# In the prologue ScalarE takes the next ctx tile's magnitude before it lays the turned tile

### What does this kernel compute?

```python
def quant_dequant_weight_128x128(w):           # w is ctx, E=4, N=K=1024, BLK=128
    wb = w.reshape(E, N // BLK, BLK, K // BLK, BLK)
    amax = jnp.max(jnp.abs(wb), axis=(2, 4), keepdims=True)
    safe = jnp.maximum(amax, W_EPS)
    q = (wb * (FP8_MAX / safe)).astype(jnp.float8_e4m3fn)
    return (q.astype(jnp.float32) * (safe / FP8_MAX)).reshape(E, N, K)
...
xq = quant_dequant_act_1x128(layernorm(x))
wq = quant_dequant_weight_128x128(ctx)
x = x + tanh(g_xattn[0]) * einsum('emk,enk->emn', xq, wq)
x = x + tanh(g_ffn[0]) * ffn(layernorm(x))     # top-k rows, attention, gated MLP
```

### What does the change do?

Step r of ACT lays the high part of ctx tile r+8 and takes the magnitude of ctx tile r+9. For r < -2 (`FIRST_X`), which is tiles 0 to 5, the laying now comes after the magnitude; from r = -2 on the order stays. Each instruction and each wait is the same as before.

```diff
                         act.activation(mag[:, :], xq[i][:, :], ACT.Abs, scale=ROUND).then_inc(S["x_magnitude"], 1)
-                    if is_tile(r + 8):
+                    if is_tile(r + 8) and r >= FIRST_X:
                         lay(r + 8, c_shi, w_hi, "w_hi_ready")
                     keep_row(r, 0)
...
                         act.activation(mag[:, :], c_slot(c)[:, :], ACT.Abs, scale=ROUND).then_inc(S["c_magnitude"], 1)
+                    if is_tile(r + 8) and r < FIRST_X:
+                        lay(r + 8, c_shi, w_hi, "w_hi_ready")
                     if is_tile(r + 2):
                         t, i, n = r + 2, (r + 2) % 2, (r + 2) // GROUP
```

### What did one profiled run look like?

One profiled execution on the slowest core, in us unless ns is written; L12 is line 12 of the kernel. 1 busy time (PEld: TensorE's weight loads), 2 busy tenths in 40 slices (PEclk: granted clock), 3 DMA queues, 4 the chain that ended last, 5 costly groups with the idle time before them and its releaser, 6 DMA issues. The chain is left out here.

```text
span 1561.9 us, 19234 instructions
## 1 busy us (share of the span) xinstructions
PE 1363.7 (87%) x6486; PEld 1111.3 (71%) x6487; DVE 1005.6 (64%) x1406; ACT 700.6 (45%) x1226; POOL 687.1 (44%) x514
## 2 busy tenths in 40 slices
PE   1168989898898836999999989999999999999997
PEld 0056777776687624777777778888888888888886
DVE  6789999999888867776667734245656156235412
ACT  2467887888867663444433433233332122222210
POOL 3247767767754323222222224433434444344442
PEclk9999999999999968999999999999999999999999
DMA  3546666655442242111111134223233332323321
GB/s 148 175 157 223 213 217 225 214 198 199 160 151 100 89 163 68 54 55 54 54 54 54 54 122 122 81 81 107 81 107 89 99 102 86 107 82 106 100 88 54
DMA packets 179709, 183.26 MB, mean 117 GB/s; under 512 B 6040, under 2 KB 153536, under 8 KB 179648
## 3 DMA queue, kind: packets, MB, share of 16 engines
q1 hardware_dynamic: 177344, 174.11, 34.3%
q0 software_dynamic: 2304, 8.39, 1.5%
HBM read 146.82 MB, written 35.65 MB: 117 GB/s over the span
## 5 line engine op out<-in xcount | busy, mean ns | idle before, releaser
L626 POOL TENSOR_TENSOR w_rest<-w_staged,w_top 128x2048 fp32r<-128x2048 f32 x72 | 331.7, 4607 | 571.9 <-ACT w_top L622 571.9
L590 PE MATMUL ps_o<-w_hi,a_hi 128*128 128x512 f32 x512 | 212.4, 415 | 43.0 <-issue 42.9
L622 ACT ACTIVATE w_top<-w_staged 128x2048 fp32r<-128x2048 f32 x72 | 137.9, 1915 | 247.5 <-PE ps_d L1522 124.0
L590 PE MATMUL ps_o<-w_hi,a_lo 128*128 128x512 f32 x512 | 204.8, 400 | 0.0
L590 PE MATMUL ps_o<-w_lo,a_hi 128*128 128x512 f32 x512 | 204.8, 400 | 0.0
L1495 DVE TENSOR_TENSOR o_lo<-act_t,o_hi 128x512 f32 x32 | 142.9, 4464 | 36.3 <-ACT o_hi L1439 36.3
L590 PEld LDWEIGHTS ps_o<-w_hi,a_hi 128*128 128x128 f32 x512 | 99.3, 194 | 72.0 <-issue 54.0
L590 PEld LDWEIGHTS ps_o<-w_hi,a_lo 128*128 128x128 f32 x512 | 99.1, 193 | 21.5
L1185 PE MATMUL ps_proj<-h_hi,w_top 128*128 128x512 f32 x256 | 107.4, 420 | 6.1 <-DVE w_rot L1107 5.8
L590 PEld LDWEIGHTS ps_o<-w_lo,a_hi 128*128 128x128 f32 x512 | 99.1, 194 | 17.8
L1502 DVE TENSOR_TENSOR x_t<-x_t,ps_d 128x512 f32 x32 | 22.0, 687 | 133.3 <-PE ps_d L1522 133.3
(11 more groups left out here) (298 smaller groups left out, 3164.8 us busy)
## 6 DMA issues: line engine op xcount, KB each, us to landing
x_ahead<-in_x_dram SPq DMA_DIRECT2D x32, 512.0 KB, 3.3
x_ring<-in_x_dram SPq DMA_DIRECT2D x32, 512.0 KB, 3.2
hidden_dram<-hid SPq DMA_DIRECT2D x32, 512.0 KB, 3.5
out_dram<-x SPq DMA_DIRECT2D x32, 512.0 KB, 2.7
w_staged<-in_L_ffn_w_gate_dram SPq DMA_DIRECT2D x32, 512.0 KB, 4.0
w_staged<-in_L_ffn_w_up_dram SPq DMA_DIRECT2D x32, 512.0 KB, 5.0
w_staged<-in_L_ffn_w_down_dram SPq DMA_DIRECT2D x32, 512.0 KB, 4.1
c_ahead<-in_ctx_dram SPq DMA_DIRECT2D x26, 512.0 KB, 3.3
```

The costliest lines, as they stand in the source:

```text
L590: last = pe.matmul(ps_o[i][:, cols], left[i][:, k, :], right[w][:, k, cols], start=n % (3 * KB) == 0, stop=n % (3 * KB) == 3 * KB - 1)
L622: act.activation(self.hi[slot][:, :, :], self.staged[slot][:, :, :], ACT.Copy).then_inc(self.hi_ready, 1)
L626: pool.tensor_tensor(self.lo[slot][:, :, :], self.staged[slot][:, :, :], self.hi[slot][:, :, :].bitcast(F32), ALU.subtract).then_inc(self. ...
```

### How long did it take before?

| | before |
|---|---|
| time, median of 3 | 1564.75 us (1563.79 to 1565.22) |
| the profiled execution | 1563.61 us, span 1561.9 us |
| PE busy | 1363.7 us (87%) |
| DVE busy | 1005.6 us (64%) |
| ACT busy | 700.6 us (45%) |
| POOL busy | 687.1 us (44%) |
| PE's part of the chain that ended last | 38% |
| first four slices of 39 us, busy tenths of PE | 1, 1, 6, 8 |
| the same of DVE | 6, 7, 8, 9 |
| DMA in these slices | 148, 175, 157, 223 GB/s |

### What happened to the run time?

Change in run time: -0.96%.

| | before | after |
|---|---|---|
| time, median | 1564.57 us (4 runs, 1563.79 to 1565.22) | 1549.71 us (4 runs, 1547.86 to 1550.85) |
| ratio, 95% interval | | 0.9904 (0.9887 to 0.9921) |
| the profiled execution, its span | 1563.61 us, 1561.9 us | 1550.52 us, 1548.8 us |
| first product starts | 95.56 us | 82.78 us |
| PE busy | 1363.7 us | 1364.7 us |

The account below looks back on a forecast made before the run. Bound by a PE, ACT and DVE chain ahead of the first product, DVE waiting last for the magnitude, then by PE. Idle 16.1 less 1.2 us for x_ahead gives 14.9; 1564.75 - 14.9 = 1549.8 us, range 1546.5 to 1555.

Parts of the forecast that it names:

- DVE waits last, for the magnitude, and the waits go: Ahead of the first product: DVE's idle before its first rounding pass, released by ACT's magnitude, goes in six turns, 16.1 us.
- The laying starts no later, since it waits for PE: ACT's high-part laying in the six turns: still waits for PE's turn, and ends before DVE has done both passes.
- What comes back: 0.4 us for x_ahead in each of three turns, 1.2 us: Shorter turns: DVE waits for the load of x_ahead, estimated 0.4 us in each of three, 1.2 us given back.
- The gain carries to the end: From r = -2 on: order unchanged, PE starts products earlier by the whole gain and stays the busy engine, 14.9 us.
- The sum of 14.9 us: Whole kernel: 16.1 us of idle less 1.2 us coming back, 14.9 us faster, 1549.8 us.
- The strongest way to the other side: Six turns: DVE ends up waiting for ACT's laying, 1.1 us each, 6.6 us slower, 1571 us; chance of slower 0.02.

### Why was the prediction right in time and sign, and wrong in one term?

The main cause of the measured 14.9 us is the order of two pieces of work on ACT. A turn is the time from one ctx tile to the next ahead of the first product. Before, the magnitude of the next ctx tile (1.1 us) stood behind the laying of the high part of the turned one (2.18 us), and DVE, which needs the magnitude for its rounding passes, waited for it in each of six turns, 16.1 us in all. Now the magnitude is done while DVE lays the low part of the tile before. Measured from DVE's second pass on tile 0, the first product starts 13.4 us earlier in the first profile of the change (65.65 against 79.05 us) and 14.3 us earlier in a second.

- **DVE waits last, for the magnitude, and the waits go.** Right. The prediction summed six idles to 16.1 us; all went. Together with 0.74 us for the load of the next x tile (x_ahead), DVE's idle before was 16.9 us, and 0.65 us is left; 0.40 us for the turned scales, twice, is the same in both and not counted. Two tests bear the cause out. With the old order and a laying made 1.1 us shorter (one ACT instruction with one block's scale in place of eight), the waits shrank by 0.8 to 1.2 us each and the kernel took 5.2 us less; with the new order the same shortening left the time as it was (0.9910 of before, against 0.9909 without the shortening). With the new order for tiles 0 to 2 alone the first product came 9.0 us earlier and the kernel took 8.4 us less, and DVE's waits for the magnitude in the other turns stayed at 2.03, 1.49 and 2.96 us.
- **The laying starts no later, since it waits for PE.** Right in five of the six turns: ACT idled 1.2 to 2.5 us for PE, with the magnitude done or with nothing to do, and laid straight after PE's turn. For tile 0 the magnitude ended at 21.09 us, 0.06 us after PE's turn at 21.03 us, so nothing was lost there either. The prediction added that the laying ends before DVE has done both rounding passes. That missed in one turn: for tile 1 it ended at 29.81 us and DVE's second pass at 28.93 us, at no cost, as DVE needed the high part only at 30.19 us.
- **What comes back: 0.4 us for x_ahead in each of three turns, 1.2 us.** This is the step that failed. The prediction had the load of x_ahead arrive late in the shorter turns. The waits for it fell from 0.74 us in two turns to 0.37 us in one. What comes back is DVE and POOL excluding each other: a rounding pass that meets POOL's scaling of a ctx tile waits until POOL is done. In the shorter turns POOL's scaling of ctx tiles 6, 7 and 8, whose start is set by their loads, falls on DVE's rounding passes, which then took 2.80, 2.00 and 1.94 us instead of 1.2. Counted by when the next instruction starts, the passes up to tile 6 lost 0.42 + 0.20 + 1.58 + 0.78 us (the first two beside POOL's scaling of tiles 3 and 5, which waits for no load there), against 0.36 before, so 2.6 us more, and the pass on tile 7 another 0.7 us. With POOL's scaling of tiles 6 and 7 held until DVE's pass was over, the two passes took 1.2 us each and the first product came 1.2 to 2.05 us earlier than in the two profiles of the change; the whole time, 1549.90 against 1548.67 us, shows none of it, within runs that differ by more. So the term was mis-sized, 3.3 us for 1.2 us, and laid to the wrong thing. In a second profile of the change, where POOL's scaling of tile 8 missed the pass on tile 7, it was 2.5 us.
- **The gain carries to the end.** Right on the whole. 12.8 us are there at the first product of the profiled execution (13.4 us less the 0.6 us by which its first loads were late) and 13.1 us in its span. The sum up to the first product: 16.9 - 0.65 = 16.2 us of idle; 0.5 us because a DVE instruction that follows another starts about 0.08 us before the recorded end of the first, which an idle undoes, in six places; less 3.3 us; that is 13.4 us.
- **The sum of 14.9 us met the median of 14.9 us, and in that closeness is luck.** The time up to the first product fell by 13.4 us in one profile and 14.3 us in the other. The measured interval of the gain, 12.4 to 17.7 us, holds both as well as the 14.9, so the runs don't tell them apart. Runs of the changed kernel differ by 3.0 and 6.2 us among themselves, and some of that goes with PE's clock in later stages: from the first product to the end of the span its two profiles took 1466.0 and 1462.5 us, at a mean granted clock of 0.966 and 0.970.
- **The strongest way to the other side**, DVE ending up waiting for the laying, didn't occur. By it the kernel would have become 6.6 us slower; the only new wait of this kind was 0.28 us for PE, in one turn.

### What carries over to other kernels?

When an engine runs two instructions per turn and only one of them feeds the engine that waits last, look at which one's inputs are there first. The idle in front of the waiting engine, read row by row and with its releaser, prices the swap; here it gave 16.1 us of which 13.4 to 14.3 us arrived. Then check what the shorter turn brings side by side: a POOL instruction started by a load doesn't move with the DVE instructions (POOL's scaling of tiles 6 and 7 came 10.6 and 12.4 us earlier, DVE's passes beside them 12.1 and 14.3 us), so look for pairs that read SBUF together, before blaming the loads.

### What did the runs show of the hardware?

- DVE's rounding passes, which have two SBUF inputs, and POOL's scaling, which reads SBUF, did not run at the same time. POOL's `TENSOR_TENSOR` of 1.90 us ended at 54.33 us and the DVE pass beside it, normally 1.2 us, ended at 55.41 us; in another pair POOL took 2.82 us as it began beside a DVE pass, and the DVE pass behind it took 2.80 us; with POOL's instruction moved away that pass took 1.22 us. Statistics on one SBUF input were not held: a `BATCH_NORM_STATS2` pair took 1.27 us with and without POOL beside it. But a small `TENSOR_SCALAR` with one SBUF input (128x32, bf16 to f32) was: it took 0.96 us beside POOL, where it takes 0.12 us in the other turns ahead of the first product. The Trainium skill, "SBUF — State Buffer", section "Who interferes with whom", states that a DVE instruction with two SBUF inputs contends with a GpSimd one that reads SBUF, and that the lock on the port pair they share is exclusive. The traces agree, with the 2.80 and 1.22 us above.
- The same pause of PE was followed by different clocks. After 2.95 us without a matmul, with PE busy for 3.05 of the 6 us from 410 to 416 us in one kernel and 3.33 in another, the granted clock of the next 6 us was 0.55 in the first, close to the level of 1.2 GHz, and 1.00 in the second, 2.4 GHz. The step took 15.64 instead of 12.79 us. That is more than the 2 us which the edit of the first kernel (POOL's scaling moved) had won ahead of the first product.
